# Scaling softmax probabilities on GpSimd, score step by score step, instead of dividing the context by transposed sums

## The diff under test

The transposed inverse sums (place "r", tile `r_inv_wide`, lines 1629, 1731, 1786 and 1864) are gone. VectorE takes the reciprocals after each score step, and GpSimd multiplies the rows of the probabilities by them in place, eight instructions for a pair. The transposes t0 and t1 wait for the last of these scalings. The context is now copied out of PSUM by ScalarE, and two of the five copies of transposed probabilities (t1, t3) move from ScalarE to VectorE. The order of the list changes: "v" goes ahead of the transposes, t3 and t4 go ahead of "q2".

```diff
-            inv_wide = sb("r_inv_wide", [P, 2, N])
...
-            T_ON_ACT = [True, True, True, True, True]
-            SHARE = len(TBANK)
+            T_ON_ACT = [True, False, True, False, True]
...
-            STEP = ["x", "s0", "f0", "r", "t0", "q0", "s1", "t1", "t2", "f1", "q1", "v", "s2", "q2", "t3", "t4"]
+            STEP = ["s0", "x", "v", "f0", "t0", "q0", "s1", "t1", "t2", "q1", "s2", "f1", "t3", "t4", "q2"]
...
-                    elif what == "r" and second:
-                        turn(*second, SHARE)
...
                     def prob_transpose(b, p, n):
                         key = (b * HP + p, n)
                         if n < 2:
-                            sring.wait_freed(pe, (p, NS - 1, n), b)
-                        if n == SHARE:
-                            pe.wait_ge(s_wide, b * HP + p + 1)
+                            pe.wait_ge(s_prob, (b * HP + p) * 2 * NS + 2 * NS - 1 + n)
+                        key = (b * HP + p, n)
                         pring.wait_empty(pe, key, 0)
-                        if n == SHARE:
-                            for t in range(TILES):
-                                ins = nc.tensor.transpose(PB[pring.slot(key)][:, t * P:(t + 1) * P],
-                                                          inv_wide[:, p % 2, t * P:(t + 1) * P], ident[:, :])
-                            pring.fill(ins, key)
-                            return
...
+                    def keep_ctx(b, p):
+                        cring.wait_full(act, p, b)
+                        cring.free(nc.scalar.activation(ctxT[:, p, :], CB[0][:, :], ACT.Copy), p)
+
                     def keep_probT(b, p, n):
                         key = (b * HP + p, n)
-                        if n == SHARE:
-                            pring.wait_full(act, key, 0)
-                            pring.free(nc.scalar.activation(ctxT[:, p, :], PB[pring.slot(key)][:, :], ACT.Copy), key)
-                        elif T_ON_ACT[n]:
+                        if T_ON_ACT[n]:
...
+                    def normalise(b, p, n):
+                        if n < 0:
+                            return
+                        pool.wait_ge(s_inv, (b * HP + p) * NS + n + 1)
+                        for e in range(2):
+                            for t in SROWS[n]:
+                                row = prob[:, p % 2, e, OFF[t]:OFF[t] + (t + 1) * P]
+                                ins = nc.gpsimd.tensor_scalar(row, row, inv[:, p % 2, e, t:t + 1], 1.0, ALU.mult, ALU.mult)
+                            ins.then_inc(s_prob, 1)
+
...
                     def step(b, p, before, final):
-                        in_turn(b, p, before, final, lambda b, p, n: None, lambda b, p: None, lambda b, p, n: None,
-                                lambda b: None, by_sin,
+                        in_turn(b, p, before, final, lambda b, p, n: normalise(b, p, n - 1), lambda b, p: None,
+                                lambda b, p, n: None, lambda b: None, by_sin,
                                 lambda k, j: ffn_pool(pool, k, j))
...
                         if p < HP:
-                            pool.wait_ge(s_inv, b * H + 2 * p + 2)
-                            if b * HP + p >= 2:
-                                pring.wait_full(pool, (b * HP + p - 2, SHARE), 0)
-                            nc.gpsimd.tensor_scalar(inv_wide[:, p % 2, :].rearrange("p (t e d) -> p t e d", t=TILES, e=2),
-                                                    inv[:, p % 2, :, :].rearrange("p e t -> p t e").unsqueeze(3)
-                                                    .broadcast_to([P, TILES, 2, DH]), 1.0, 1.0, ALU.mult, ALU.mult)                                .then_inc(s_wide, 1)
+                            normalise(b, p, NS - 1)
...
-                    def inverses(b, p):
-
+                    def inverses(b, p, n):
+                        if n < 0:
+                            return
                         for e in range(2):
-                            sring.wait_freed(dve, (p, NS - 1, e), b)
-                            nc.vector.reciprocal(inv[:, p % 2, e, :], total[:, p % 2, e, :]).then_inc(s_inv, 1)
+                            sring.wait_freed(dve, (p, n, e), b)
+                        rows = slice(min(SROWS[n]), max(SROWS[n]) + 1, 2)
+                        nc.vector.reciprocal(inv[:, p % 2, :, rows], total[:, p % 2, :, rows]).then_inc(s_inv, 1)
...
-                    def share_ctx(b, p):
-                        cring.wait_full(dve, p, b)
-                        pring.wait_freed(dve, (b * HP + p, SHARE), 0)
-                        cring.free(nc.vector.tensor_tensor(ctxT[:, p, :], CB[0][:, :], ctxT[:, p, :], ALU.mult), p)
-
...
                         def rows(b, p, n):
                             maxima(b, p, n)
+                            inverses(b, p, n - 1)
...
                         if p < HP:
-                            inverses(b, p)
+                            inverses(b, p, NS - 1)
```

More of the change, by code:

```diff
@@ L1449, in hybrid_block @@
             CROSSINGS = DH // half
-            PKEYS = [(g - 1, int(place[1:])) if place[0] == "t" else (g - 2, SHARE) for g in range(B * HP + 2)
-                     for place in STEP if place[0] == "t" and 0 < g <= B * HP or place == "r" and g >= 2]
+            PKEYS = [(g - 1, int(place[1:])) for g in range(1, B * HP + 1) for place in STEP if place[0] == "t"]
             sring = Ring(sem, "rope_scores", 3, [(p, n, e) for p in range(HP) for n in range(NS) for e in range(2)])
@@ L1466, in hybrid_block @@
             s_high2 = sem("rope_xT_high")
-            s_wide = sem("rope_inv_wide")
+            s_prob = sem("rope_prob")
             s_last_out = sem("rope_last_out_tile")
@@ L1749, in step @@
                     def step(b, p, before, final):
-                        in_turn(b, p, before, final, exps, lambda b, p: None, keep_probT, keep_input, keep_projected,
+                        in_turn(b, p, before, final, exps, keep_ctx, keep_probT, keep_input, keep_projected,
                                 lambda k, j: ffn_act(act, k, j))
@@ L1834, in maxima @@
                             ins.then_inc(s_top[n], 1)
-                    def inverses(b, p):
+                    def inverses(b, p, n):
+                        if n < 0:
+                            return
                         for e in range(2):
-                            sring.wait_freed(dve, (p, NS - 1, e), b)
-                            nc.vector.reciprocal(inv[:, p % 2, e, :], total[:, p % 2, e, :]).then_inc(s_inv, 1)
+                            sring.wait_freed(dve, (p, n, e), b)
+                        rows = slice(min(SROWS[n]), max(SROWS[n]) + 1, 2)
+                        nc.vector.reciprocal(inv[:, p % 2, :, rows], total[:, p % 2, :, rows]).then_inc(s_inv, 1)
                     def keep_probT(b, p, n):
-                        if n == SHARE or T_ON_ACT[n]:
+                        if T_ON_ACT[n]:
                             return
@@ L1878, in step @@
                             norm.dve_apply(dve, b + 1, src(b + 1), lambda t: xn[:, t, :])
-                        in_turn(b, p, before, final, rows, share_ctx, keep_probT, keep_input, rotate,
+                        in_turn(b, p, before, final, rows, lambda b, p: None, keep_probT, keep_input, rotate,
                                 side)
```

## The computation

```python
def _L0_attn_b_ref(x, wqkv, wo):
    qkv = jnp.einsum('bsh,hf->bsf', x, wqkv).reshape(b, s, 3, H, D)
    q, k, v = (qkv[:, :, 0], qkv[:, :, 1], qkv[:, :, 2])
    q = rope_alternate(q, pos)
    k = rope_alternate(k, pos)
    q = q / jnp.sqrt(jnp.float32(D)).astype(q.dtype)
    logits = jnp.einsum('bqhd,bkhd->bhqk', q, k)
    causal = jnp.where(jnp.tril(jnp.ones((s, s), dtype=bool))[None, None], 0.0, NEG_INF)
    probs = jax.nn.softmax(logits + causal, axis=-1)
    ctx = jnp.einsum('bhqk,bkhd->bqhd', probs, v).reshape(b, s, H * D)
    return jnp.einsum('bsf,fh->bsh', ctx, wo)

x = x + _L0_attn_a_ref(_layernorm(x), ...)
x = x + _L0_ffn_ref(_layernorm(x), ...)
x = x + _L0_attn_b_ref(_layernorm(x), L0_attn_b_wqkv, L0_attn_b_wo)
x = x + _L0_ffn_ref(_layernorm(x), ...)
```

## Where the time went without the edit

| what | value |
|---|---|
| time, median of 3 runs | 1467.88 us (1467.09 to 1469.19) |
| the profiled execution's own time | 1464.01 us |
| its span in the profile | 1462.2 us |
| TensorE matmul busy (PE) | 1344.8 us, 92% |
| TensorE weight load (PEld), overlaps PE | 1037.2 us, 71% |
| VectorE busy (DVE) | 848.7 us, 58% |
| ScalarE busy (ACT) | 836.8 us, 57% |
| GpSimd busy (POOL) | 378.9 us, 26% |

### One profiled run, no edit

How to read it: one execution, slowest core, us unless ns; L and a number is a source line. 1 busy time by engine, 2 the same in 40 slices (tenths; PEclk the granted TensorE clock), 3 DMA queues, 4 the chain that set the end, 5 groups by cost and what they waited for, 6 DMA issues and landing times.

```text
span 1462.2 us, 27018 instructions
## 1 busy us (share of the span) xinstructions
PE 1344.8 (92%) x10138; PEld 1037.2 (71%) x10138; DVE 848.7 (58%) x2171; ACT 836.8 (57%) x2128; POOL 378.9 (26%) x402
## 2 busy tenths in 40 slices
PE   5999999999999996899999899999899998999973
PEld 4778878797887874567767667777567776667652
DVE  3436255453635456776766686676586766676533
ACT  2453353526344332678677587676676775776731
POOL 1114142123304113422322232232232323223000
PEclk8999999999999997899999999999999999999995
DMA  5421000000000001111111011011011111011000
GB/s 173 90 61 30 1 1 2 0 2 1 1 1 1 1 1 58 58 37 42 40 54 49 16 59 37 30 66 52 22 45 45 46 57 45 33 41 44 16 0 15
DMA packets 38480, 50.20 MB, mean 34 GB/s; under 512 B 7696, under 2 KB 19792, under 8 KB 37968
## 3 DMA queue, kind: packets, MB, share of 16 engines
q1 hardware_dynamic: 36736, 47.16, 9.8%
q10 hardware_dynamic: 1616, 1.32, 0.3%
HBM read 10.70 MB, written 4.19 MB: 10 GB/s over the span
## 4 chain that ended last, share of the span: by engine, by line
PE 42%; DVE 8%; ACT 5%; issue 3%; POOL 2%; DMA 0%; SPq 0%; POOLq 0%; DVEq 0%; PEldq 0%
PE bank L1606 10%; PE bank L1654 8%; PE bank L1636 8%; PE bank L1589 5%; PE bank L1680 3%; ACT r_prob L1720 3%; DVE r_ntop L1830 3%; PE bank L1585 2%; PE bank L1629 1%; POOL r_crossed L1767 1%; PE bank L1614 1%; PE bank L532 1%; DVE r_xn L224 1%; PE bank L482 1%; DVE r_ctxT L1864 1%
## 5 line engine op out<-in xcount | busy, mean ns | idle before, releaser
L1720 ACT ACTIVATE r_prob<-bank,r_ntop 128x512 f32<-128x512 f32 (+3 forms) x512 | 264.7, 526 | 228.2 <-DVE r_ntop L1830 227.0
L1830 DVE TENSOR_REDUCE r_ntop<-bank 128x1 f32<-128x512 f32 (+3 forms) x512 | 220.6, 482 | 85.4 <-PE bank L1614 84.5
L1767 POOL TENSOR_TENSOR r_crossed<-r_crossed,rope_sb 128x512 f32<-128x512 f32 x128 | 170.5, 1335 | 265.5 <-DMA r_crossed<-r_straight 265.5
L1606 PE MATMUL bank<-r_kT,r_qT 64*128 64x256 f32 (+1 forms) x1536 | 196.4, 375 | 26.0 <-ACT r_prob L1720 25.2
L1636 PE MATMUL bank<-ident,r_prob 128*128 128x128 f32 x1280 | 178.2, 279 | 6.5 <-ACT r_ctxT L1731 6.4
L1606 PEld LDWEIGHTS bank<-r_kT,r_qT 64*128 64x128 f32 x1536 | 128.6, 192 | 77.3 <-issue 71.7
L1636 PEld LDWEIGHTS bank<-ident,r_prob 128*128 128x128 f32 x1280 | 146.5, 142 | 26.9 <-issue 17.9
L1654 PE MATMUL bank<-r_probT,r_vals 128*64 128x512 f32 (+3 forms) x1024 | 151.9, 439 | 0.0
L1189 ACT ACTIVATE prob<-shifted 128x392 f32<-128x392 f32 x64 | 34.5, 540 | 202.1 <-DVE shifted L1341 202.1
L1736 ACT ACTIVATE r_probT<-bank 128x512 f32<-128x512 f32 x256 | 147.5, 609 | 2.8 <-PE bank L1636 2.8
L1272 POOL TENSOR_TENSOR prob<-prob,inv 128x392 f32<-128x392 f32 x64 | 55.5, 867 | 337.7 <-DVE inv L1348 337.7
(11 more groups left out here) (245 smaller groups left out, 2358.8 us busy)
## 6 DMA issues: line engine op xcount, KB each, us to landing
r_crossed<-r_straight SPq DMA_DIRECT2D x256, 128.0 KB, 2.0
wqkv_sb<-in_L_attn_a_w_qkv_dram SPq DMA_DIRECT2D x1, 1536.0 KB, 7.9
wide<-in_L_attn_b_wqkv_dram SPq DMA_DIRECT2D x3, 512.0 KB, 3.6
out_dram<-x SPq DMA_DIRECT2D x6, 256.0 KB, 2.8
unmixed<-cmat SPq DMA_DIRECT2D x8, 128.0 KB, 3.2
wide<-unmixed SPq DMA_DIRECT2D x1, 1024.0 KB, 4.7
mixed<-wide SPq DMA_DIRECT2D x1, 1024.0 KB, 4.5
cmat<-mixed SPq DMA_DIRECT2D x8, 128.0 KB, 5.4
```

Source lines behind the costliest of these rows:

```text
L1606: nc.tensor.matmul(dst[e][:, at + lo:at + hi], qT[rows[e], p, t * P:(t + 1) * P], kT[rows[e], p, lo:hi], start=(at + lo == 0), stop=False, ...
L1720: ins = nc.scalar.activation(prob[:, p % 2, e, OFF[t]:OFF[t] + w], SB[sring.slot((p, n, e))][:, at:at + w], ACT.Exp, bias=ntop[:, p % 2, e ...
L1767: nc.gpsimd.tensor_tensor(crossed[:, g % C, :], crossed[:, g % C, :], rope_sb[:, 1, :], ALU.mult)\
L1830: ins = nc.vector.tensor_reduce(ntop[:, p % 2, e, t:t + 1], SB[sring.slot((p, n, e))][:, at:at + w], AX_X, ALU.max, negate=True)
```

## Measured

Change in run time: +2.6%.

The changed kernel takes 1505.72 us (median of 4 runs, 1505.07 to 1514.16) beside 1468.54 us for the kernel before on the same chip: 2.55% slower, ratio 1.0255 with a 95% interval of 1.0222 to 1.0288. The profiled execution spans 1503.3 us.

A forecast was written before the change was run, and what follows sets the result against it. The prediction took TensorE to bound the stage, busy 668.35 of 700 us. From 1467.88 us it took 31 us for the dropped transposes and added 16 us of new waiting: 1453 us, range 1428 to 1500.

The forecast's parts named there:

- The transposes of the inverse sums leave the path, 31 us.: On TensorE, dropping the four transposes of the inverse sums was to save 0.49 us for each of 64 pairs, 31 us.
- The start-to-start reading of 0.49 us: On TensorE, the inverse sums' transposes start 0.49 us ahead of the next transposes; taken as the saving for each pair.
- ScalarE and VectorE stay off the path: ScalarE and VectorE were to trade one pass over a bank for another and not set the time.
- The scalings cost 0.55 to 0.85 us each, 5.7 us for a pair, and GpSimd keeps pace.: On GpSimd, eight scalings, about 5.7 us, and two sine products were to take 8.4 us of a pair's 12 us.
- The transposes' wait costs 16 us.: On TensorE, transposes waiting for GpSimd's last scaling were to add 0.25 us to a pair, 16 us in all.
- The strongest way to the other side: Dearer scalings or VectorE and GpSimd contending for SBUF: waits over 1 us for most pairs, 70 us, about 1507 us; slower 0.35.

## Looking back

### Why the prediction was wrong

A step of the kernel handles one pair of heads on all engines; eight steps make a sequence, and in the third step of a sequence the layer norm for the next one is computed.

**The main cause.** The kernel became 37 us slower (1468.54 to 1505.72 us) because GpSimd, an engine that is 45% busy, now does things in an order in which other engines wait for it. About 23 us are the next sequence's layer norm, queued on GpSimd behind the scalings: with the norm's two operations moved ahead of the second score step's scalings, and nothing else, the changed kernel took 1483.22 us (ratio to the kernel before 1.0099 instead of 1.0255). About 14 us are the transposes' wait for the last scaling: with scalings into a spare tensor and no wait the kernel took 1491.03 us (1.0159). With both out of the way, and the old order of the places in a step's program, it ran as the kernel before (0.9973, interval 0.994 to 1.0006). The first difference is uncertain by 7 us, the second by 8.

**"The transposes of the inverse sums leave the path, 31 us."** This step failed. With three of the four transposes taken out of the kernel before, the time did not change (ratio 1.0003, 0.9972 to 1.0034), where three quarters of the 31 us would be 23. The start-to-start reading of 0.49 us was right, but it was no gain. TensorE was busy nearly all the time because the order of the places had filled its waits with work. In a step without slot work the second scores started 1.75 us after the transposes did, with four transposes and with one; with one, TensorE waited for ScalarE to free a bank. A full row did not mean that TensorE set the pace: in that step the ring of score banks, passing through VectorE's maxima and ScalarE's exponentials, did. So it also failed that ScalarE and VectorE stay off the path.

**"The scalings cost 0.55 to 0.85 us each, 5.7 us for a pair, and GpSimd keeps pace."** The size held: 347.3 us in the profile for 64 pairs are 5.4 us each, and GpSimd is idle for 267 of 700 us. The means were 963 ns at 512 columns, above the range, and 587 to 627 ns for the others, at its foot. But these are means of two kinds of scalings: undisturbed, one took 0.37 to 0.69 us and a pair 4.2 us, and the rest is the stretching beside VectorE (last section).

**"The transposes' wait costs 16 us."** The size held: taking the wait away gave 14 us. But the step was about an even 0.25 us for each pair; in the trace 37.9 us of TensorE's idle time stand in 19 waits, so the even charge came out by luck. That the new order gives TensorE enough to do before the transposes was right and mattered: with the old order, the same wait cost about 68 us (1.0655 with it, 1.0195 without).

**What the sum left out.** GpSimd's other work. The prediction counted the queue (scalings, sine product, scaling) only up to the transposes. It did not ask who else waits for what stands behind them. In the third step of each sequence VectorE waited up to 4.8 us for the norm, 28.1 us in all where it had been 2.4 us; late maxima then held the scores. Part of it comes back: the intervals from the third step to the fourth grew by 35.3 us over the seven sequences, and those after them shrank by 20.7 us. All other intervals grew by 25.1 us, most of it with the transposes' wait: without that wait, 18.7 us of it were gone. Without the 31 us the predicted sum is 1468 + 16 = 1484 us, and the norm's 23 us make it 1507.

**The strongest way to the other side.** The slower case was given as 1507 us, near what was measured, but by luck, on other grounds: waits of over 1 us in most pairs, or VectorE and GpSimd keeping each other off SBUF. Neither was the main loss. The sharing is real (last section), yet with the norm and the wait out of the way the kernel with all 512 scalings was as fast as the kernel before. The range ended at 1500 us, below this case, and every case kept the gain of 31 us; only the waits were doubted.

**Not settled.** What the new order costs by itself inside the changed kernel: alone in the kernel before it cost 61 us, but there ScalarE still made all copies of the transposes, and without the scaling's wait the old and the new order cost the same. The combination of both repairs in the new order was not tried, so that 23 and 14 us add up there is not shown. Nor is the lower clock behind the gaps priced apart: from 640 to 1380 us TensorE's mean granted clock was 0.97 in the changed kernel and 1.00 with the norm moved ahead, so a part of the 23 us may be TensorE at 1.2 GHz, the lower of its two levels.

### What to carry to other kernels

Before work is taken off an engine that looks full, ask whether its busy time fills a wait: take part of that work out in a test, or look for the buffer that the next step of the engine needs and when it comes free. When work goes to an idle engine, list all that already stands in that engine's queue near it, and for each piece who waits for it; an engine that is idle half of the time can still be late. An operation that others wait for, and whose inputs are ready, belongs ahead of a batch of new work, in the idle time.

### What the runs showed of the hardware

A GpSimd scaling by a column operand and a VectorE product of two SBUF tensors stretched each other, and it was mostly the one that started second that took longer. In the trace of the changed kernel 287 of the 512 scalings ran beside no such product. Their medians were 371 ns at 128 columns, 476 at 256, 584 at 384 and 691 at 512: by an estimate from these four, 0.26 us and 0.84 ns for each column. The 110 scalings beside which a product began only later had the same medians within 6 ns. The 115 that began while a product ran had medians of 1316, 1422, 1019 and 1124 ns. So the means by shape (587, 595, 627 and 963 ns) mix the length of a scaling with what ran beside it. A pair of 256-column scalings took 1.00 us at 1061.15 us, with no such product beside it, and 2.85 us in another step, beside such products; the timelines of GpSimd and VectorE there:

```profile
1102.34 2.85 POOL L1757 TENSOR_SCALAR r_prob<-r_prob,r_inv 128x256 f32<-128x256 f32 x2
```

```profile
1102.15 1.28 DVE L624 TENSOR_TENSOR wide<-wide,best 128x1024 f32<-128x1024 f32 x1
1103.36 0.68 DVE L1806 TENSOR_TENSOR r_kT<-r_by_cos,r_crossed 128x512 f32<-128x512 f32 x1
```

The other way round, a 512-column product of VectorE, 0.68 us where it ran alone, took 1.50 us at 1050.70 us, when GpSimd had begun a sine product at 1050.39 us.

The Trainium skill says so in GPSIMD Engine Reference, section Specifications: GpSimd shares its SBUF interfaces with VectorE and contends with VectorE instructions that have two SBUF inputs. The trace agrees, by 2.85 against 1.00 us. The same page, section Engine selection, calls GpSimd roughly line-rate for operations with one input. The trace agrees for a scaling that ran undisturbed: 691 ns at 512 columns, against 671 ns on average for a 512-column copy out of PSUM on VectorE. With what ran beside them the 512-column scalings took 963 ns on average.
